# Expert gates spread over the rows by DMA instead of by matmul, in a fused MoE, Mamba, MoE kernel

## The diff under test

The matmuls that spread the gates go, with their constant. VectorE writes each expert's gate to four columns (`join`), and after the transposes four DMAs per sequence read rows of `gT` over and over into one SBUF tile `gate[c]` per pair. For a routed pair Silu is written back to its bank PG; VectorE multiplies PU by the gates (`gated`, now beside Silu), then that by Silu from PG (`product`). The gates are no longer split in two parts. In the steps the orders change: the gates are turned ahead of the up products of pair 1, the router's product comes right behind these, and VectorE does the last pair of a sequence at the beginning of the next step. The steps at the stages' ends follow the same pattern; GpSimd's order moves a little.

```diff
-    def parts(self):
-        self.chain(lambda: self.dve.tensor_copy(self.r.gparts[:, :, :, 0], self.r.gk[:, :, :]))
-        self.chain(lambda: self.dve.tensor_tensor(self.r.gparts[:, :, :, 1], self.r.gk[:, :, :], self.r.gparts[:, :, :, 0], ALU.subtract))
     def place(self):
+        grid = [P, SEQ_TILES, TOP, E]
+        self.chain(lambda: self.dve.tensor_tensor(self.r.placed[:, :, :, :], self.r.one[:, :, :, :],
+                                                  self.r.gk[:, :, :].rearrange("p t (k o) -> p t k o", o=1).to_broadcast(grid),
+                                                  ALU.mult))
+    def join(self):
+        grid = [P, SEQ_TILES, E, COPIES]
+        a, b = (self.r.placed[:, :, k, :].rearrange("p t (e o) -> p t e o", o=1).to_broadcast(grid) for k in range(TOP))
         self.own.ready()
...
+        self.dve.tensor_tensor(self.r.gates[:, :, :].rearrange("p t (e c o) -> p t e c o", e=E, c=COPIES)[:, :, :, :, 0], a, b,
+                               ALU.add).then_inc(self.r.gates_ready, 1)
...
+    def spread_gates(self, sp, s):
+        sp.wait_ge(self.gT_ready, s + 1)
+        for c in range(1, PAIRS):
+            if s:
+                sp.wait_ge(self.prod_ready, self.chunk(s - 1, c) + 1 + self.CREDIT[self.prod_ready])
+            rows = 2 * COPIES * ROW_STEP
+            src = self.tiles.gT[(c - 1) * rows:c * rows:ROW_STEP, :].rearrange("p (o l) -> p o l", o=1)\
+                .to_broadcast([2 * COPIES, H // COPIES, L])
+            sp.dma_start(self.tiles.gate[c][:, :], src).then_inc(self.spread_in[c], 16)
...
         def silu(s, p, c):
             n, b = chunk(s, c), buf(p, c)
             act.wait_ge(self.up_ready, n + 1)
-            act.wait_ge(self.prod_ready, n - 1 + CREDIT[self.prod_ready])
-            act.activation(sil[b][:, :], self.PG[b][:, :], ACT.Silu).then_inc(self.sil_ready, 1)
+            out = self.PG[b] if c else sil
+            act.activation(out[:, :], self.PG[b][:, :], ACT.Silu).then_inc(self.sil_ready, 1)
...
@@ scalar step
             high_part(s - 1, 4)
+            gates_out(s, p)
             silu(s, p, 1)
-            gates_out(s, p)
...
+        def gated(s, p, c):
+            n, b = chunk(s, c), buf(p, c)
+            dve.wait_ge(self.up_ready, n + 1)
+            dve.wait_ge(self.spread_in[c], s * 16 + 16)
+            dve.tensor_tensor(pr[b][:, :], gate[c][:, :], PU[b][:, :], ALU.mult).then_inc(self.gated_ready, 1)
         def product(s, p, c):
             n, b = chunk(s, c), buf(p, c)
             dve.wait_ge(self.sil_ready, n + 1)
...
+            a, other = (pr[b], PG[b]) if c else (sil, PU[b])
+            dve.tensor_tensor(h[c][:, :], a[:, :], other[:, :], ALU.mult).then_inc(self.prod_ready, 1)
...
@@ vector step (new order)
+            gated(s - 1, 1 - p, 4)
+            product(s - 1, 1 - p, 4)
+            product(s, p, 0)
             norm.stats(dve, s + 2)
             routing.x_low(dve, s + 1, 1 - p, PT)
             norm.moments(dve, s + 2, p)
             norm.variance(dve, s + 2, p)
             g.logits()
             g.largest(0)
             g.equal(0)
             g.order()
+            g.first_of()
+            gated(s, p, 1)
             g.mark(0)
+            product(s, p, 1)
             g.remove()
             g.largest(1)
+            g.distance()
+            gated(s, p, 2)
             g.equal(1)
+            product(s, p, 2)
             g.order()
             g.first_of()
+            gated(s, p, 3)
             g.mark(1)
+            product(s, p, 3)
             g.denominator()
             g.weights()
+            residual(s - 1)
             g.place()
+            g.join()
...
@@ tensor step
             down(s - 1, 2)
+            gates_turn(s, p)
             up(s, p, 1)
-            gates_turn(s, p)
+            routing.router(pe, s + 1, 1 - p, PS)
             down(s - 1, 3)
-            up_gate(s, p, 2)
-            gates_spread(s, p, 1)
-            up_value(s, p, 2)
-            routing.router(pe, s + 1, 1 - p, PS)
+            up(s, p, 2)
             down(s - 1, 4)
-            gates_spread(s, p, 2)
             up(s, p, 3)
             back(s - 1)
             down(s, 0)
-            gates_spread(s, p, 3)
             up(s, p, 4)
             down(s, 1)
-            gates_spread(s, p, 4)
```

More of the change, by code:

```diff
@@ L28 @@
 HGROUPS = HEADS // BLOCKS
-GATE_STEP = P // TOP
+COPIES = 4
+ROW_STEP = P // (E * COPIES)
 ARTANH = [1.0 / (2 * k + 1) for k in range(8)]
@@ L156 @@
 class Gates:
-    OPS = 18
+    OPS = 17
     def __init__(self, routing, dve, s, p, bank):
@@ L239, in __init__ @@
         self.gk = sb("gk", [P, SEQ_TILES, TOP])
-        self.gparts = sb("gparts", [P, SEQ_TILES, TOP, 2], F32R)
-        self.spots = R["spots"]
-        (self.xT_ready, self.xh_ready, self.xl_ready, self.logits_ready, self.dm_ready, self.ed_ready, self.spots_ready,
+        self.placed, self.gates = sb("placed", [P, SEQ_TILES, TOP, E]), R["gates"]
+        (self.xT_ready, self.xh_ready, self.xl_ready, self.logits_ready, self.dm_ready, self.ed_ready, self.gates_ready,
          self.gate_own) = (ctx.enter_context(nc.semaphore(f"{tag}_{n}")) for n in (
-             "xT_ready", "xh_ready", "xl_ready", "logits_ready", "dm_ready", "ed_ready", "spots_ready", "gate_own"))
+             "xT_ready", "xh_ready", "xl_ready", "logits_ready", "dm_ready", "ed_ready", "gates_ready", "gate_own"))
     def clear(self, dve):
@@ L302, in __init__ @@
         self.up_ready, self.sil_ready, self.prod_ready = sem("up_ready"), sem("sil_ready"), sem("prod_ready")
-        self.bc_ready, self.h_ready, self.hh_ready, self.hl_ready = (
-            sem("bc_ready"), sem("h_ready"), sem("hh_ready"), sem("hl_ready"))
+        self.gated_ready, self.hh_ready, self.hl_ready = sem("gated_ready"), sem("hh_ready"), sem("hl_ready")
+        self.spread_in = [None] + [sem(f"spread_in{c}") for c in range(1, PAIRS)]
         self.down_done, self.oT_ready, self.back_ready, self.x_done = (
@@ L333, in tiles_of @@
         t = Ops()
-        t.gT = [sb(f"gT{p}", [P, L], F32R) for p in range(2)]
-        t.sil = [sb(f"sil{b}", [P, L]) for b in range(2)]
+        t.gT = sb("gT", [P, L])
+        t.gate = [None] + [sb(f"gate{c}", [P, L]) for c in range(1, PAIRS)]
+        t.sil = sb("sil", [P, L])
         t.pr = [sb(f"pr{b}", [P, L]) for b in range(2)]
@@ L349, in buf, with store, all_stored @@
         return (p * PAIRS + c) % 2
[L351 to L354, removed]
+    def spread_gates(self, sp, s):
[7 more added lines that the diff above has]
+            sp.dma_start(self.tiles.gate[c][:, :], src).then_inc(self.spread_in[c], 16)
+    def store(self, sp, s, out_dram):
+        sp.wait_ge(self.x_done, s + 1 + self.CREDIT[self.x_done])
+        sp.dma_start(out_dram[s], self.X[:, s * SEQ_TILES:(s + 1) * SEQ_TILES, :]).then_inc(self.stored, 16)
+    def all_stored(self, sp):
         sp.wait_ge(self.stored, 16 * B)
@@ L382, in gates_out @@
             act.wait_ge(self.gTp_ready, s + 1)
-            act.activation(gT[p][:, :], self.PB[:, :], ACT.Copy).then_inc(self.gT_ready, 1)
+            if not isinstance(s, int) or s:
+                act.wait_ge(self.spread_in[PAIRS - 1], s * 16)
+            act.activation(gT[:, :], self.PB[:, :], ACT.Copy).then_inc(self.gT_ready, 1)
         def silu(s, p, c):
@@ L432, in product @@
             dve.wait_ge(self.sil_ready, n + 1)
[L433 to L441, removed]
             dve.wait_ge(self.hl_ready, n + 1 - PAIRS + CREDIT[self.hl_ready])
-            dve.tensor_tensor(h[c][:, :], pr[b][:, :], PB[:, :], ALU.mult).then_inc(self.h_ready, 1)
+            if c:
+                dve.wait_ge(self.gated_ready, s * (PAIRS - 1) + c)
+            a, other = (pr[b], PG[b]) if c else (sil, PU[b])
+            dve.tensor_tensor(h[c][:, :], a[:, :], other[:, :], ALU.mult).then_inc(self.prod_ready, 1)
         def residual(s):
@@ L454, in last_low, with step @@
             dve.tensor_tensor(hl[c][:, :], h[c][:, :], hh[c][:, :], ALU.subtract).then_inc(self.hl_ready, 1)
-        def step(s, p, first=False):
+        def step(s, p):
             g = Gates(routing, dve, s + 1, 1 - p, self.PS)
-            if not first:
-                product(s, p, 0)
+            gated(s - 1, 1 - p, 4)
+            product(s - 1, 1 - p, 4)
+            product(s, p, 0)
             norm.stats(dve, s + 2)
@@ L462, in step @@
             norm.moments(dve, s + 2, p)
-            product(s, p, 1)
             norm.variance(dve, s + 2, p)
-            gated(s, p, 1)
             g.logits()
-            product(s, p, 2)
             g.largest(0)
@@ L470, in step @@
             g.order()
-            gated(s, p, 2)
[L472 to L478, removed]
+            g.first_of()
+            gated(s, p, 1)
+            g.mark(0)
+            product(s, p, 1)
+            g.remove()
+            g.largest(1)
+            g.distance()
+            gated(s, p, 2)
             g.equal(1)
-            gated(s, p, 3)
-            g.distance()
+            product(s, p, 2)
```

(162 more changed lines are left out.)

51 lines of the change are left out of this document (15 added, 36 removed).

## The computation

```python
def ffn(x):                                   # E=8 experts, D=128, H=64, 2 shared, top 2
    logits = xf @ router_w + router_b
    topk_vals, topk_idx = jax.lax.top_k(logits, 2)
    sparse = jnp.full_like(logits, -jnp.inf).at[rows, topk_idx].set(topk_vals)
    gates = jax.nn.softmax(sparse, axis=-1)
    routed = vmap(lambda w1, w3, w2: silu(xf @ w1) * (xf @ w3) @ w2)(w1, w3, w2)
    return einsum('etd,te->td', routed, gates) + shared_experts(xf)
x = x + 0.5 * ffn(layernorm(x))
x = x + mamba(layernorm(x))
x = x + 0.5 * ffn(layernorm(x))
```

## The kernel as it stood

| what | value |
|---|---|
| median of 3 runs | 424.6 us |
| the profiled execution, its own time | 422.38 us |
| its span | 420.6 us |
| TensorE busy | 396.7 us (94%) |
| VectorE busy | 335.7 us (80%) |
| ScalarE busy | 277.7 us (66%) |
| GpSimd busy | 229.7 us (55%) |

### Profiler output for the unedited kernel

One profiled execution on the slowest core, in us unless ns is written; L12 is line 12 of the kernel. 1 busy time (PEld: TensorE's weight loads), 2 busy tenths in 40 slices (PEclk: granted clock), 3 DMA queues, 4 the chain that ended last, 5 costly groups with the idle time before them and its releaser, 6 DMA issues.

```text
span 420.6 us, 9212 instructions
## 1 busy us (share of the span) xinstructions
PE 396.7 (94%) x2622; PEld 319.9 (76%) x2622; DVE 335.7 (80%) x1174; ACT 277.7 (66%) x573; POOL 229.7 (55%) x268
## 2 busy tenths in 40 slices
PE   6889999999999899999999999989999999999995
PEld 2667877788778788777788777778778778878783
DVE  6799889888988778686857686866788988898873
ACT  3667666656677955858584949496656665666562
POOL 5357566656662483636362727283157566756662
PEclk9999999999999889999989999999999999999999
DMA  8500000000000000000000000000000000000001
GB/s 229 144 4 1 2 0 0 0 0 0 0 2 2 0 2 2 2 2 2 0 0 0 0 0 0 0 0 0 4 0 1 28 25 0 25 25 25 0 26 51
DMA packets 14569, 6.31 MB, mean 15 GB/s; under 512 B 4984, under 2 KB 14416, under 8 KB 14544
## 3 DMA queue, kind: packets, MB, share of 16 engines
q1 hardware_dynamic: 14112, 5.93, 5.1%
q10 hardware_dynamic: 432, 0.09, 0.1%
HBM read 3.92 MB, written 2.10 MB: 14 GB/s over the span
## 4 chain that ended last, share of the span: by engine, by line
PE 56%; DVE 17%; issue 12%; ACT 11%; DMA 1%; DVEq 1%; POOL 1%; POOLq 0%; ACTq 0%
PE bank L64 12%; PE bank L66 11%; PE bank L65 11%; ACT m_XB L1205 5%; DVE ffn_eq L180 3%; PE bank L531 3%; PE bank L504 2%; DVE ffn_h L443 2%; PE bank L1552 2%; PE bank L1639 2%; ACT mamba_xn L143 2%; PE bank L254 2%; PE bank L274 2%; DVE ffn_pr L436 1%; PE bank L273 1%
## 5 line engine op out<-in xcount | busy, mean ns | idle before, releaser
L362 POOL TENSOR_TENSOR ffn_hl<-ffn_h,ffn_hh 128x512 fp32r<-128x512 f32 x78 | 100.5, 1289 | 64.8 <-ACT ffn_hh L397 64.8
L389 ACT ACTIVATE ffn_sil<-bank 128x512 f32<-128x512 f32 x80 | 47.7, 596 | 62.7 <-PE bank L66 62.5
L397 ACT ACTIVATE ffn_hh<-ffn_h 128x512 fp32r<-128x512 f32 x80 | 50.3, 629 | 6.1 <-DVE ffn_h L443 4.2
L443 DVE TENSOR_TENSOR ffn_h<-ffn_pr,bank 128x512 f32<-128x512 f32 x64 | 43.6, 681 | 4.9 <-issue 1.6
L436 DVE TENSOR_TENSOR ffn_pr<-ffn_sil,bank 128x512 f32<-128x512 f32 x64 | 43.2, 675 | 4.4 <-ACT ffn_sil L389 4.4
L1205 ACT ACTIVATE m_XB<-m_xdt 32x128 f32<-32x128 f32 x124 | 38.1, 307 | 1.6
L64 PE MATMUL bank<-ffn_hh,wd_hi 128*128 128x512 f32 x80 | 36.1, 452 | 2.6 <-POOL ffn_hl L362 2.6
L1077 POOL TENSOR_TENSOR m_rstd<-m_ve,const 128x4 f32<-128x4 f32 x8 | 8.3, 1033 | 53.4 <-DVE m_ve L1356 53.4
L64 PE MATMUL bank<-ffn_xh,wg_hi 128*128 128x512 f32 x80 | 32.3, 404 | 0.0
L143 ACT ACTIVATE ffn_xn<-X,ffn_shift,ffn_rstd 128x128 f32 (+1 forms) x68 | 29.2, 482 | 4.5 <-POOL ffn_shift L126 4.4
L66 PE MATMUL bank<-ffn_hh,wd_lo 128*128 128x512 f32 x80 | 31.6, 395 | 0.0
(11 more groups left out here) (247 smaller groups left out, 1155.1 us busy)
## 6 DMA issues: line engine op xcount, KB each, us to landing
X<-L_attn_u SPq DMA_DIRECT2D x8, 256.0 KB, 4.1
out<-X SPq DMA_DIRECT2D x8, 256.0 KB, 2.3
const<-constants SPq DMA_DIRECT2D x1, 414.0 KB
wg_in<-L_ffn_routed_w SPq DMA_DIRECT2D x1, 256.0 KB, 3.9
wu_in<-L_ffn_routed_w SPq DMA_DIRECT2D x1, 256.0 KB, 3.5
wd_in<-L_ffn_routed_w SPq DMA_DIRECT2D x1, 256.0 KB, 2.9
wo_rows<-L_attn_W_out SPq DMA_DIRECT2D x1, 128.0 KB
rbc<-L_attn_W_in SPq DMA_DIRECT2D x5, 8.0 KB
```

The source lines that it names most:

```text
L362: pool.tensor_tensor(hl[c][:, :], h[c][:, :], hh[c][:, :], ALU.subtract).then_inc(self.hl_ready, 1)
L389: act.activation(sil[b][:, :], self.PG[b][:, :], ACT.Silu).then_inc(self.sil_ready, 1)
L397: act.activation(hh[c][:, :], h[c][:, :], ACT.Copy).then_inc(self.hh_ready, 1)
L443: dve.tensor_tensor(h[c][:, :], pr[b][:, :], PB[:, :], ALU.mult).then_inc(self.h_ready, 1)
```

## Forecast, written ahead of the run

TensorE was taken to set the pace before the change and VectorE to be the limit after it, at 12.7 us per sequence. The sum was 424.6 - 9.6 - 0.7 + 2 = 416 us, between 406 and 427.

## On the chip

Slower: a run takes 10.2% more time than it did.

| what | before | after |
|---|---|---|
| median | 423.83 us (4 runs) | 467.02 us (4 runs, 465.64 to 470.31) |
| ratio after to before | | 1.102 (95% interval 1.093 to 1.111) |
| profiled execution, its span | 420.6 us | 466.5 us |
| TensorE, VectorE busy | 396.7, 335.7 us | 401.4, 360.8 us |
| one repeated step of an expert stage | 14.0 us | 16.0 us |

A forecast was written before the change was run, and what follows sets the result against it.

The forecast's parts named there:

- Four matmuls less are 64 x 0.23 = 14.7 us, nearly all on the path.: Both gated stages, TensorE: four spreading matmuls of 0.23 us leave each sequence, 64 in all, 14.7 us nearly all on the path.
- VectorE then needs 12.3 to 12.7 us per sequence.: Gated stages: VectorE becomes the limit; 12.7 us taken against a sequence of about 13.3, saving 0.6 us in each of 16.
- The large operations stay at their 0.68 us.: VectorE in the gated stages: Silu written to its bank and the swapped factors leave the large operations at 0.68 us.
- The wait for the router should vanish.: VectorE's one regular wait, 0.47 us for the router's product, should vanish with the new order.
- The first spread lands 5.5 us after the gates are closed and its reader comes at 6, so it just fits.: Steady steps: gates' copy ends some 2.8 us after VectorE closes them, first spread lands near 5.5, reader comes about 6.
- The 2.3 us of the stores before the change: Landing time after issue of a 256 KB DMA from SBUF, 2.3 us, read from the profile before the change.
- the 4.1 us of the loads: Landing time after issue of a 256 KB DMA on loads, 4.1 us, read from the profile before the change.
- About 1 us lost at each stage's first sequence.: First sequence of each gated stage: nothing hides the DMA, about 1 us lost, twice, so 2 us added.
- 0.7 us won at the very end.: Kernel's end: the last pair's product no longer waits behind Silu and another product in a row, 0.7 us saved.
- The way to the other side that was named: Spreads on one queue land 1 to 1.5 us late, VectorE waits every step, banks hold TensorE: 430 us; slower outcome 0.15.

## Looking back

### Why the prediction was wrong

The forecast was 416 us, faster than before; measured were 467 us, slower by 43. **The main cause is that VectorE's small operations on the gates, once reordered, ran into GpSimd's low parts.** A VectorE operation with two SBUF inputs that starts while GpSimd subtracts a 128x512 tile (1.29 us) doesn't run until that ends: an operation of 0.20 us lasted up to 1.33 us. Such waits took 1.6 us of each 14.0 us step before and 3.2 us of a 16.0 us step after. With some of these tiles held in PSUM, so that each of these operations but the last reads one input from there, the changed kernel took 443.4 instead of 467.0 us, and its step 14.0 us again. These 23.6 us are the waits old and new: the same edit in the kernel before the change gained 4.8 us, so about 19 of the 43 us are what the new order added to them. With the waits out of both kernels the changed one is still 23.9 us behind. The four DMAs per sequence account for 13.6 us of that, since without them it took 429.8 us; the rest lies outside the repeated steps.

This agrees with the Trainium skill, "SBUF — State Buffer", section "Who interferes with whom", by which a VectorE instruction with two SBUF inputs contends with a GpSimd instruction that reads SBUF and the later one blocks until the first is done, while `tensor_reduce` never does on trn2. The traces agree on both (1.32 us against 0.19 us for a reduction beside the same low part), and on one point they differ: beside GpSimd's power of 128x4, which reads SBUF too and takes 1.04 us, the same two-input operations ran at 0.19 us.

Point by point:

- "Four matmuls less are 64 x 0.23 = 14.7 us, nearly all on the path." This was about half right in size. With the small tiles in PSUM and the spreads left out after each stage's first sequence, the step was 13.0 us; the kernel with its spreading matmuls and the same tiles in PSUM had 13.5, TensorE busy for 20.00 of 20 us in both. That is 0.5 us a sequence where 0.9 was counted. And none of it reached the end, since TensorE was not alone at the limit.
- "VectorE then needs 12.3 to 12.7 us per sequence." **This is the step that failed.** It took a sequence for 13.3 us, where the closings of the gates lie 14.0 us apart, and scaled busy time with that. More than the arithmetic it missed what the busy time was made of: rows with a mean of 677 ns for 128x32 and 746 ns for 128x4, beside rows of 0.19 us for the same form, are waits. Waits depend on where GpSimd stands at that moment, so they can't be carried into a new order. VectorE was busy for about 12.7 us of a step before and 14.8 after (18.18 and 18.54 of 20 us, an estimate with steps of 14.0 and 16.0), and the step became 16.0 us.
- "The large operations stay at their 0.68 us." They did: 0.684 to 0.687 us.
- "The wait for the router should vanish." It stayed, at 0.67 us a step.
- "The first spread lands 5.5 us after the gates are closed and its reader comes at 6, so it just fits." It lands later: issued at 384.63 us for gates closed at 381.71, and 3.8 to 4.1 us from issue to reader where the reader waited (24.52 to 28.59, 386.15 to 389.92, 447.70 to 451.66), so near 7 us after the gates. It went unseen in most repeated steps only because the stretched operations delayed the reader. Once these were short, the wait was 0.95 us a step, and leaving the spreads out brought another 13.6 us, from 443.4 to 429.8. So the DMA takes back the matmuls' whole gain even without the stretched operations: 14.0 us a step with it, as before the change. The 2.3 us of the stores before the change were the wrong row to lean on; the 4.1 us of the loads beside it was nearer. The Trainium skill, "DMA: Bandwidth & Descriptors", section "Anatomy of one DMA — SWDGE (gpsimd) path", has about 2.0 us plus bytes over 436 GB/s for a DMA issued by GpSimd, which gives an estimate of 2.6 us for 256 KB; the measured 4 us, with four issued in a row by another queue, decides here.
- "About 1 us lost at each stage's first sequence." It was right for the second stage, where VectorE waited 1.1 us. In the first, 9.4 us were lost by the second closing of the gates. There the spreads stood in the one SP queue behind 29 loads of weights, each 0.4 us and more of issue, and were issued 5.8 us after the gates were ready; VectorE waited 7.7 us, and TensorE, idle for it, was granted 0.66 of its full clock from 20 to 40 us. With the spreads issued between the loads the kernel took 460.8 us, 6.2 us less; with them ahead of all the loads it took 469.7 us, since the loads then came late for their own readers.
- "0.7 us won at the very end." There VectorE waited 4.5 us for the last sequence's spreads, and the end was 4.0 us longer.
- The way to the other side that was named, spreads landing 1 to 1.5 us later than counted for 430 us, is real but was hidden: it shows once the stretched operations are gone (14.0 us a step, 443.4 us), and is then worth 13.6 us.

What stays open: from the last repeated step of the first stage to the second closing of the second stage the changed kernel lost 9.2 us, 6.9 of them before the Mamba stage's first masked product on VectorE (20.9 and 27.8 us from the eighth closing to it). The wait for the spreads there is 2.9 us; with the small tiles in PSUM and without spreads the stretch was still 6.6 us longer than before the change. Which part of the new order costs that was not tried. Nor was it tried whether an order with the gates' operations away from the low parts would do as much as PSUM does.

### What to carry to other kernels

A small operation whose mean is several times that of its own form elsewhere in the trace is a wait that counts as busy: look in the timeline for the GpSimd operation that ends with it, and give the small operation an input in PSUM or another place in the order, before a change is costed on that engine's busy time. A saving on one engine is worth no more than the distance to the next engine's step, and here TensorE at 99% and VectorE at 91% busy stood at the same limit. A remedy is also to be tried in the kernel before the change: only the difference between its two gains (23.6 and 4.8 us here) is the change's doing. When DMAs take over a task inside a step, count from the moment that they are issued to their reader (here 4 us), and look at what else their queue must issue first.

### What the runs showed of the hardware that was not expected

- A two-input VectorE operation on 128x32 in SBUF took 0.19 us alone and up to 1.33 us beside a GpSimd subtraction of 1.29 us, and where it was held it ended within 0.1 us of the subtraction's end; with one input in PSUM it took 0.20 us beside the same subtraction. A GpSimd power of 128x4, 1.04 us long, held nothing up.
- Moving five small tiles to unused columns of a PSUM bank cost nothing in the operations (0.196 us for 128x32) and made the kernel before the change 1.0% faster, 419.5 us.
- Four DMAs that read rows of SBUF repeatedly into SBUF, 256 KB each, kept their queue for 3.2 us and their first reader ran 3.8 to 4.1 us after the first issue where it waited for them.
